# A 63-tap filter as products over transposed 128-token stretches, placed ahead of the first T product

## The edit

The activations `v` are kept for all pairs with 96 zero tokens ahead of each batch. TensorE transposes 64 stretches of 128 tokens (8 a batch, each begins 32 tokens behind the last) and ScalarE copies them to `windows`. The filter of one channel is then, for each head, one product of a Toeplitz tile of 128x32 with the column of that channel in the 64 stretches, into 32 partitions of the bank. All 32 channels are filtered before the first iteration. The first iteration gets lists of its own; the load of `w2` moves from the start into its scan. `w2_sb`, `psq`, `x1`, `cen2`, `hm`, `lg`, `oh` and `o_t` share the memory of `windows`.

```diff
-FIR_FIRST = 20
+WINDOWS = B * NC
-rest = [("fir", channel) for channel in range(FIR_FIRST, DH)]
-for items in SCAN[:-1]:
-    if rest and not any(what == "g" for what, _ in items):
-        items.append(rest.pop(0))
-SCAN[6].append(("split", 0))
-SCAN[9].append(("reload", 0))
-SCAN[12].append(("split", 1))
+FIRST_START = [("conv", 0), ("conv", 1), ("k_silu", 0), ("k_hc", 0), ("t16t", 0), ("t16", 0), ("y_out", 0),
+               ("conv", 2), ("t32", 0), ("t32_add", 0), ("vb", 0), ("moved", 0), ("conv", 3), ("w", 0), ("q_silu", 0),
+               ("w_out", 0), ("q_hc", 0)]
+FIRST_SCAN = [[("beta", 0), ("qk_sq", 0), ("norms", 0)], [("tanh", 0), ("centre", 0)], [("square", 0), ("beta_hc", 0)],
+              [("spread", 0)], [("centre", 3), ("square", 3)], [("spread", 3)], [("split", 0), ("reload", 0)], [("norm", 0)],
+              [], [], [("g", 0)], [("g", 1), ("mask", 0), ("load_down", 0)], [("centre", 1), ("square", 1)], [("spread", 1)],
+              [("split", 1)], []]
+FIRST_TAIL = [item for item in TAIL if item != ("spread", 1)]
...
-        FIR = (2, 3, 5, 6)
+        FIR = (4, 5, 6, 7)
...
-            sp.wait_ge(s["ln_ms"], 2)
-            sp.dma_start(w2_sb[:], w2.rearrange("e (c p) d -> p (e c) d", p=P)).then_inc(s["expert_loaded"], 16)
...
+            def window(i):
+                pe.wait_ge(s["v_silu"], i + 1)
+                for part in range(4):
+                    g = 4 * i + part
+                    if g == 0:
+                        pe.wait_ge(s["xt_copied"], NPAIR)
+                    freed(pe, "win_copied", g - 1)
+                    for j in range(4):
+                        b, n = divmod(4 * part + j, NC)
+                        ins = pe.transpose(ps[2 + g % 2][:, P * j:P * j + P], vf[i][:, b, C * n:C * n + P], ident[:, :])
+                    ins.then_inc(s["win_done"], 1)
+
             def long_filter(c):
-                for lag in range(LAGS):
-                    ins = heads(ps[FIR[c // 8]], c % 8 * B * NC, B * NC,
-                                lambda q: toep[q, c, C * lag:C * lag + C],
-                                lambda q: v_hc[q, :, 2 - lag:2 - lag + NC, c],
-                                start=(lag == 0), stop=(lag == LAGS - 1))
+                col = c % 8 * WINDOWS
+                for h in range(H):
+                    ins = pe.matmul(ps[FIR[c // 8]][C * h:C * h + C, col:col + WINDOWS], toep[:, h, c, :],
+                                    windows[:, :, DH * h + c], start=True, stop=True, skip_group_check=True)
                 if c % 8 == 7:
                     ins.then_inc(s["fir_done"], 1)
...
+            window(0)
             project_v(3)
-            pe.wait_ge(s["v_ready"], NPAIR)
+            for i in range(1, NPAIR):
+                window(i)
+            pe.wait_ge(s["win_copied"], WINDOWS // 4)
+            pe.wait_ge(s["v_silu"], NPAIR)
             pe.wait_ge(s["toep_loaded"], 16)
-            for c in range(FIR_FIRST):
+            for c in range(DH):
                 long_filter(c)
-            pe.wait_ge(s["long_ready"], 2)
...
                         freed(pe, "ex_in", t)
+                        pe.wait_ge(s["long_ready"], 4)
                         pe.wait_ge(s["aoff_ready"], t1)
...
-                run(START)
-                scan = SCAN if u is not None else LAST_SCAN
+                run(START if b is not None else FIRST_START)
+                scan = FIRST_SCAN if b is None else SCAN if u is not None else LAST_SCAN
...
+            def window(i):
+                for g in range(4 * i, 4 * i + 4):
+                    act.wait_ge(s["win_done"], g + 1)
+                    act.activation(windows[:, 4 * g:4 * g + 4, :], ps[2 + g % 2][:, :].rearrange("p (w d) -> p w d", w=4),
+                                   ACT.Copy).then_inc(s["win_copied"], 1)
+
+            project_v(1)
+            project_v(2)
+            window(0)
+            project_v(3)
             for i in range(1, NPAIR):
-                project_v(i)
+                window(i)
...
+                def load_down(_):
+                    act.wait_ge(s["fir_done"], DH // 8)
+                    act.dma_start(w2_sb, w2.rearrange("e (c p) d -> p (e c) d", p=P)).then_inc(s["expert_loaded"], 16)
```

More of the change, by code:

```diff
@@ L25 @@
 KS, KL = 3, 63
-LAGS = 3
+BLOCKS = 4
+PAD = P - C
 NP = 4
@@ L32 @@
 A1_VEC, A2_VEC, MIX_VEC, A1_POOL, B_VEC = 6, 22, 5, 28, 16
-ONES_READY, PADS_READY, ALL_CONSTS = 1, 7, 33
+ONES_READY, PADS_READY, ALL_CONSTS = 1, 9, 35
 WARM = 27
-FIR_FIRST = 20
+WINDOWS = B * NC
 def gv(*halves):
@@ L81 @@
         ("softmax", 0), ("fuse", 9), ("add", 3)]
-rest = [("fir", channel) for channel in range(FIR_FIRST, DH)]
-for items in SCAN[:-1]:
-    if rest and not any(what == "g" for what, _ in items):
-        items.append(rest.pop(0))
-assert not rest
-SCAN[6].append(("split", 0))
-SCAN[9].append(("reload", 0))
-SCAN[12].append(("split", 1))
+FIRST_START = [("conv", 0), ("conv", 1), ("k_silu", 0), ("k_hc", 0), ("t16t", 0), ("t16", 0), ("y_out", 0),
[6 more added lines that the diff above has]
+FIRST_TAIL = [item for item in TAIL if item != ("spread", 1)]
 LAST_SCAN = [[item for item in items if item not in (("centre", 1), ("square", 1))] for items in SCAN]
@@ L135, in build @@
         long_hc = sb("long_hc", B * NC, DH)
-        toep_room = sb("toep_room", DH * LAGS * C)
-        toep = toep_room[:, :].rearrange("p (c k) -> p c k", c=DH)
+        toep_room = sb("toep_room", H * DH * C)
+        toep = toep_room[:, :].rearrange("p (h c k) -> p h c k", h=H, c=DH)
         early_sb = sb("early_sb", D + H + KS)
@@ L150, in build @@
         w11_lo, w12_lo = sb("w11_lo", E, FF), sb("w12_lo", E, FF)
-        w2_sb = sb("w2_sb", E * FC, D)
+        shared = sb("shared", WINDOWS * D)
+        windows = shared[:, :].rearrange("p (w d) -> p w d", w=WINDOWS)
+        (w2_room, psq_room, x1_room, cen2_room, hm_room, lg_room, oh_room, o_t) = parts(
+            shared, E * FC * D, NP * TOK, 2 * NT * D, NT * D, 2 * TOK, M * C, M * DH, TOK)
+        w2_sb = w2_room.rearrange("p (i d) -> p i d", d=D)
         temp, table_out = sb("temp", 4), sb("table_out", 2 * NPAIR)
@@ L163, in build @@
         st = sb("st", 3, 2 * B)
-        v_room = sb("v_room", 4 * TOK + 8)
-        vf = [v_room[:, (TOK + 4) * k:(TOK + 4) * (k + 1)].rearrange("p (b l) -> p b l", b=2) for k in range(2)]
-        sf = [v_room[:, TOK * k + 8:TOK * k + TOK + 8].rearrange("p (b l) -> p b l", b=2) for k in (2, 3)]
+        v_room = sb("v_room", 6 * TOK + 8 * PAD)
+        wide = TOK + 2 * PAD
+        vf = [v_room[:, wide * k:wide * k + wide].rearrange("p (b l) -> p b l", b=2) for k in range(NPAIR)]
+        sf = [v_room[:, NPAIR * wide + TOK * k:NPAIR * wide + TOK * k + TOK].rearrange("p (b l) -> p b l", b=2) for k in range(2)]
         qf, kf, tb = sb("qf", M, C), sb("kf", M, C), sb("tb", M, C)
@@ L187, in build @@
         delta_hc = sb("delta_hc", M, DH)
-        psq = sb("psq", NP, M, DH)
+        psq = psq_room.rearrange("p (a m d) -> p a m d", a=NP, m=M)
         pcen = toep_room[:, 0:NP * TOK].rearrange("p (a m d) -> p a m d", a=NP, m=M)
@@ L194, in build @@
         stats, stats_t = sb("stats", M, C), sb("stats_t", M, C)
-        hm = sb("hm", 2, TOK)
-        lg = sb("lg", M, C)
+        hm = hm_room.rearrange("p (k n) -> p k n", k=2)
+        lg = lg_room.rearrange("p (m c) -> p m c", m=M)
         lb = sb("lb", M, NP)
         g0, gm, g1, pr = sb("g0", M), sb("gm", M), sb("g1", M), sb("pr", M, NP)
[L199 to L203, removed]
+        oh = oh_room.rearrange("p (m d) -> p m d", m=M)
+        x1_two = [x1_room[:, NT * D * k:NT * D * k + NT * D].rearrange("p (j d) -> p j d", d=D) for k in range(2)]
+        cen2 = cen2_room.rearrange("p (j d) -> p j d", d=D)
         sq2 = psq[:, NP - 1, :, :].rearrange("p m d -> p (m d)").rearrange("p (j d) -> p j d", d=D)
@@ L226, in build @@
         xn_ready xt_done xt_copied v_proj v_silu v_ready short_first short_ready ln_cen ln_sq ln_ms ln_rs
-        fir_done long_ready temp_act temp_vec stats_zero
+        win_done win_copied fir_done long_ready temp_act temp_vec stats_zero
         q_done k_done beta_done q_silu k_silu b_tanh bt_ready qk_ready qk_squared ms_ready rn_ready beta_ready kq_ready
@@ L317, in _ @@
             sp.wait_ge(s["short_ready"], NPAIR)
+            sp.wait_ge(s["win_done"], WINDOWS // 4)
             sp.dma_start(raw, w11.rearrange("e d f -> d e f")).then_inc(s["raw_loaded"], 16)
@@ L333, in _ @@
             link(pool.memset(mh[:], -0.5))
-            for z in (xnp[:, :, 0:KS], v_hc[:, :, 0:2, :], vf[0][:, :, 0:2], vf[1][:, :, 0:2]):
+            for z in (xnp[:, :, 0:KS], v_hc[:, :, 0:2, :], *(v[:, :, 0:PAD] for v in vf)):
                 link(pool.memset(z, 0.0))
@@ L621, in g_half @@
                         scores(u1, half)
-                def fir(c):
-                    if b is None:
-                        long_filter(c)
                 def hidden_x(_):
@@ L716, in router @@
                         ins.then_inc(s["r_done"], 1)
```

(45 more changed lines are left out.)

## The computation

```python
q = short_conv(x @ Wq.T); k = short_conv(x @ Wk.T); v = short_conv(x @ Wv.T)   # 4 taps, silu
beta = sigmoid(x @ Wb.T)
# delta rule, per chunk of 32 tokens
q, k = l2norm(q), l2norm(k); v = v * beta; kb = k * beta
A = -tril(kb @ k.T, -1);  T = inverse(I - A)      # by forward substitution
u = T @ v;  w = T @ kb
for each chunk i:                                 # the scan, state S
    u_i = u - w @ S;  o = q @ S + tril(q @ k.T) @ u_i;  S = S + k.T @ u_i
short = causal_conv(v, fir_short_w)               # per channel, 3 taps
longp = causal_conv(v, fir_long_w)                # per channel, 63 taps
paths = (short, longp, delta, v)
# gate from hidden_states and mean/variance of every path -> mix of the paths -> norm -> Wo
```

## Baseline

| | before |
|---|---|
| time, median of 3 runs | 418.43 us (417.43 to 422.95) |
| span of the profiled execution | 417.8 us |
| PE busy | 344.7 us (83%), 6382 matmul records |
| DVE busy | 275.6 us (66%) |
| ACT busy | 145.8 us (35%) |
| POOL busy | 92.0 us (22%) |
| long filter, PE | 24.6 us in 768 records, 282 ns each, four at a time |
| granted clock of PE, 40 to 60 us | 0.89 |
| granted clock of PE, 60 to 80 us | 0.59 |

### One profiled run, no edit

One profiled execution on the slowest core, in us unless ns is written; L12 is line 12 of the kernel. 1 busy time (PEld: TensorE's weight loads), 2 busy tenths in 40 slices (PEclk: granted clock), 3 DMA queues, 4 the chain that ended last, 5 costly groups with the idle time before them and its releaser, 6 DMA issues.

```text
span 417.8 us, 14313 instructions
## 1 busy us (share of the span) xinstructions
PE 344.7 (83%) x6382; PEld 256.7 (61%) x6382; DVE 275.6 (66%) x639; ACT 145.8 (35%) x264; POOL 92.0 (22%) x152
## 2 busy tenths in 40 slices
PE   7987946876466879689798886899789899979997
PEld 7444933455323555566577655668676667868886
DVE  3889811048757455967775579779865776868754
ACT  1443403130252335145242351454335255233221
POOL 3861000052370206144020061530200000200000
PEclk9999886695677777989999999999999899988999
DMA  7331360001502000111100001120000000000000
GB/s 251 131 99 27 42 140 3 3 3 20 126 2 39 4 2 2 29 15 13 28 4 2 2 28 27 16 38 5 2 3 28 2 2 2 0 2 1 25 2 25
DMA packets 42668, 12.47 MB, mean 30 GB/s; under 512 B 35440, under 2 KB 41712, under 8 KB 42480
## 3 DMA queue, kind: packets, MB, share of 16 engines
q1 hardware_dynamic: 39440, 9.47, 10.6%
q10 hardware_dynamic: 3168, 2.10, 1.6%
HBM read 8.68 MB, written 2.88 MB: 28 GB/s over the span
## 4 chain that ended last, share of the span: by engine, by line
PE 47%; DVE 20%; issue 12%; POOL 8%; DMA 7%; ACT 3%; SPq 1%; POOLq 0%; DVEq 0%; ACTq 0%
PE ps L565 17%; PE ps L460 10%; PE ps L608 9%; PE ps L504 6%; DMA a_d<-a_hc 2%; DVE v_room L1224 2%; DVE x L1243 2%; DMA a_it<-a_d 2%; DMA t<-t_d 1%; POOL rn L373 1%; DMA t_d<-t_it 1%; PE ps L640 1%; PE ps L632 1%; POOL t_it L397 1%; PE ps L714 1%
## 5 line engine op out<-in xcount | busy, mean ns | idle before, releaser
L608 PE MATMUL ps<-w_sb,v_room 128*128 128x128 f32 x512 | 63.9, 279 | 4.7 <-DVE v_room L1224 2.2
L608 PEld LDWEIGHTS ps<-w_sb,v_room 128*128 128x128 f32 x512 | 61.9, 194 | 9.3 <-DVE v_room L1224 4.3
L565 PE MATMUL ps<-x_hi,w_sb 128*128 128x512 f32 x128 | 61.0, 477 | 4.7 <-issue 1.9
L1224 DVE TENSOR_TENSOR v_room<-toep_room,ps 128x512 f32<-128x512 f32 x64 | 43.4, 683 | 29.6 <-PE ps L565 16.7
L858 ACT ACTIVATE toep_room<-ps 128x512 f32<-128x512 f32 x64 | 38.0, 596 | 63.1 <-PE ps L565 55.3
L565 PE MATMUL ps<-x_hi,w_lo 128*128 128x512 f32 x128 | 52.6, 411 | 0.6 <-issue 0.6
L565 PE MATMUL ps<-x_lo,w_sb 128*128 128x512 f32 x128 | 52.5, 410 | 0.0
L1243 DVE SCALAR_TENSOR_TENSOR x<-ps,rs,x 128x128 f32<-128x128 f32 x128 | 35.9, 342 | 9.4 <-PE ps L608 9.2
L373 POOL TENSOR_TENSOR rn<-ss,mh 128x16 f32<-128x16 f32 x8 | 23.0, 2899 | 69.4 <-DVE ss L1074 69.4
L407 POOL TENSOR_TENSOR g<-gm,mh 128x16 f32<-128x16 f32 x4 | 11.6, 2906 | 103.4 <-DVE gm L1344 103.4
L565 PEld LDWEIGHTS ps<-x_hi,w_sb 128*128 128x128 f32 x128 | 25.1, 196 | 14.0 <-issue 4.1
(11 more groups left out here) (199 smaller groups left out, 594.5 us busy)
## 6 DMA issues: line engine op xcount, KB each, us to landing
toep_room<-in_toep SPq DMA_DIRECT2D x1, 1536.0 KB, 12.3
a_d<-a_hc SPq DMA_DIRECT2D x4, 256.0 KB, 4.0
t<-t_d SPq DMA_DIRECT2D x4, 256.0 KB, 3.0
v_room<-in_w SPq DMA_DIRECT2D x1, 1024.0 KB, 6.4
v_room<-in_w ACTq DMA_DIRECT2D x1, 1024.0 KB, 9.4
taps_room<-in_taps SPq DMA_DIRECT2D x1, 768.0 KB, 5.8
x_sb<-in_x SPq DMA_DIRECT2D x1, 768.0 KB, 9.1
out_y<-x ACTq DMA_DIRECT2D x3, 256.0 KB, 2.3
```

Of the source, the lines that this page charges most:

```text
L565: ins = pe.matmul(bank[:, :], a[cols].bitcast(F32R), c[:, :].bitcast(F32R), start=(k == 0), stop=(k == 2))
L608: ins = pe.matmul(yb[:, P * j:P * j + P], fu[:, e % 2, f, P * j:P * j + P], w2_sb[:, FC * e + f, :], start=(f == 0), stop=(f == FC - 1))
L1224: dve.tensor_tensor(fu[:, e % 2, f, :], sg[:, i % 2, :], ps[VALUE[bank_of(p, i)]][:, :], ALU.mult).then_inc(s["fu_ready"], 1)
```

## On the chip

Slower: a run takes 1.7% more time than it did.

| | before | changed |
|---|---|---|
| time, median | 419.34 us (417.43 to 422.95, 4 runs) | 424.04 us (423.3 to 425.64, 4 runs) |
| ratio to before, 95% interval | | 1.017 (1.0121 to 1.0218) |
| span of the profiled execution | 417.8 us | 421.8 us |
| TensorE matmul records | 6382 | 5934 |
| long filter on TensorE | 24.6 us in 768 records | 9.52 us in 256 records |

The kernel became slower by 4.7 us, although the filter's products take less than half their time. Executions of one kernel scattered more in the later measurements (the kernel before: 411.51 to 426.66 in 13 runs), so the experiments are read from their traces first. Medians are over all runs, while a ratio with an interval leaves out the slow ones, over 1.5% above the fastest of their kernel; where three of four runs were slow, no such ratio is given.

A forecast was written before the change was run, and what follows sets the result against it. The bound was the chain of score products, masked scores, DMA round trip with triangular inverse, T product and scan. Scores 15 to 16 us behind a scan start near 79 take 8 to 9 us off: 409.5 us, range 401 to 419.

The forecast's parts named there:

- The gain of 8 to 9 us: Chain to the second T product: shortened by 8 to 9 us through earlier masked scores, everything later moving with it.
- The filter ahead of the T product: Before the first T product: all filter products take 10 us (7 to 17), T product starts near 64.5, about 6 later.
- the last copy: Before the filter: 64 transposes alternate with ScalarE copies of 0.6 us, the last copy expected near 50.5 us.
- the products behind it: Between filter and first T product: two products moved ahead, costed at 4 us.
- The first scan: Behind the first T product: one of three product pairs (3.78 us each) leaves the list; scan begins near 79.
- the stall of 4.17 us: Behind the first T product's start: part of the 4.17 us of issue gap may go.
- The masked scores of the next pair: In the first scan: twelve filter channels leave, normalising and scores come earlier; ready 15 to 16 us after scan start, not 24.
- Everything later moves with it. Later iterations keep their lists.: Behind the second T product: the 8 to 9 us lead carries through to the end, with later lists unchanged.
- The way to the other side: Filter 20 us or more, T product near 76, scan near 91; with half clock 422 us; slower by over 2%: 0.14.

## Looking back

### Why the prediction was wrong

The prediction was 409.5 us, a gain of some 9 us. Measured were 424.04 us against 419.34, a ratio of 1.017 (1.0121 to 1.0218).

**The main cause.** The kernel became slower by 5.2 us behind the second T product, because its TensorE instructions were cut into blocks at other places. They arrive in blocks of 256 (pieces of 16,384 bytes in the trace; stalls lie 253 to 255 records apart), and at borders inside dense 32x32 products TensorE stands still, until 1.3 to 1.5 us after the next piece has landed. Removing 896 of its instructions moved all later borders by half a block. In the unchanged lists behind the second T product stalls of 2.20 and 2.44 us came up, with a granted clock of 0.64 and 0.58 behind them (1.00 there before), and that part went from 286.5 to 291.7 us. With 32 idle products (128 instructions) added to the changed kernel in a wait that part took 285.4 us; with 64 (a whole block) 295.4 us; the kernel before with the same 32 products went from 286.5 to 293.5 us, and its time to 424.76 us, ratio 1.0131 (1.0028 to 1.0233). As the 32 products move no buffer and no load, the memory that the change shares and the load it moves are not the cause. Three executions with the borders in one place took 285.4, 285.6 and 286.5 us for this part, five with the borders half a block away 290.3 to 295.4 us; from the third T product on it was 210.9 to 212.5 against 217.3 to 221.1 us.

The gain of 8 to 9 us that should have stood against this loss was missing for a second cause, the order of the first iteration's lists.

**Step by step.**

- The filter ahead of the T product was costed at 10 us, with the T product near 64.5: it took 9.52 us and the T product started at 64.50. Right, though the exact time owes something to luck: the last copy ended 0.9 us later than forecast (51.4), and the filter and the products behind it took 0.8 us less.
- The first scan was forecast to begin near 79: it began at 74.1. TensorE came out of the filter busy, its granted clock was 0.91 from 60 to 80 us (0.59 before), and the stall of 4.17 us inside the T product did not recur there. This was in favour of the change.
- The masked scores of the next pair were forecast 15 to 16 us behind the start of the scan. They came 102.9 - 74.1 = 28.8 us behind it, where the kernel before had taken 24.3. This is the first step that failed. The prediction said that the normalising and the scores come earlier, but the new lists put them later: the score products stand behind the fifth of eight scan steps instead of the fourth, the normalising stands behind VectorE's 3.5 us of weight splitting instead of ahead of it, and ScalarE waits for that splitting in the middle of the scan (4.68 us idle) to issue a reload. A stall of 3.49 us at a block border and a clock of 0.50 came on top. With the splits and the reload put behind the score products the masked scores were ready at 94.1, 19.4 us behind the start of the scan at 74.7, the second T product started at 121.5 instead of 130.1, and the kernel took 413.3 us, ratio 0.9887 (0.982 to 0.9953). So 15 to 16 us was too short in that order too. With the reload alone moved back by two entries, ScalarE's wait fell to 2.24 us and the T product started at 126.0; how much of these 4.1 us is the wait, and how much the shorter stalls of that run, is open.
- "Everything later moves with it. Later iterations keep their lists." This is the step that turned a lost gain into a loss. The order was kept, the time was not, for the cause above: 5.2 us more in work with unchanged lists.
- The way to the other side that the prediction named, column groups that do not overlap and a filter of 20 us or more, was not what happened. Instruction blocks were in no term of its sum.

**The sum.** The second T product came 1.2 us sooner, the rest took 5.2 us longer: 4.0 us, the difference of the spans (421.8 and 417.8). With both causes mended, reordered lists and 32 idle products, the kernel took 411.09 us (402.17 to 412.94) beside 420.48 (0.978). That this is near the forecast 409.5 does not bear out the forecast's sum: the scan started sooner than forecast, and the scores took longer behind it than forecast. What stays open is how much of a stall's cost is the stall and how much the clock behind it: no run held one of them fixed. The 16 expert records took 2.05 us behind a stall of 1.92 us with the reordered lists, and 2.64 us behind one of 1.93 us with 64 idle products.

### What to carry to other kernels

When a change removes or adds instructions on an engine that runs dense small products, the stalls without a visible cause can move to other places in code that nobody touched; compare the "issue" idle of unchanged stretches in both traces before looking for a cause in the data path, and shift the stream by a few idle instructions in a wait to test it. Compare a new order list with the old one entry by entry, and read it engine by engine: an item that waits for another engine's long operation holds up all that stands behind it on its own engine, here the state copies of a scan. A gain at the start of a chain counts only if the next link of that chain moves with it.

### What was not expected of the hardware

- 32 products that do nothing, placed in a wait, made the span 4.5 us shorter in one version (421.8 to 417.3) and 8.0 us longer in another (417.8 to 425.8, in a run of 427.58 us; the medians of the same measurement are 419.9 and 424.76); 64 of them left the stalls in the same products.
- Four products of 128x32 by 64 columns for the four column groups took 9.52 us / 32 = 0.30 us a channel; the twelve products of 32x32 tiles had taken 13.39 us / 20 = 0.67 us.
- Stalls at block borders reached 4.17 us (before) and 3.49 us (changed) in 32x32 products, where 128 records take about 1.3 us at full clock. The piece on which each waited had landed 1.3 and 1.5 us before TensorE went on.
